# GpSimd issues the register-addressed transfers of an attention and expert kernel in place of SyncE

**Profile.** One profiled execution on the slowest core, in us unless ns is written; L12 is line 12 of the kernel. 1 busy time (PEld: TensorE's weight loads), 2 busy tenths in 40 slices (PEclk: granted clock), 3 DMA queues, 4 the chain that ended last, 5 costly groups with the idle time before them and its releaser, 6 DMA issues.

```text
span 2324.7 us, 36100 instructions
## 1 busy us (share of the span) xinstructions
PE 2125.5 (91%) x11458; PEld 1820.6 (78%) x11458; DVE 1440.3 (62%) x1738; ACT 1040.3 (45%) x1373; POOL 385.4 (17%) x211
## 2 busy tenths in 40 slices
PE   9998999999897899999988999999998899679976
PEld 7776887787797788777878988778788787458876
DVE  4665778865454557886546664888654466655445
ACT  3433655544244345554414444555433245653333
POOL 3552123430000003333000001344200000000000
PEclk9998999999998979999998997999999899989988
DMA  4212655532653745653266574555246367864633
GB/s 162 73 63 105 214 190 196 192 120 83 195 166 106 250 140 193 214 198 104 82 187 187 173 240 152 191 193 188 87 125 182 108 205 242 293 210 137 199 102 109
DMA packets 227883, 380.93 MB, mean 164 GB/s; under 512 B 82149, under 2 KB 147685, under 8 KB 225637
## 3 DMA queue, kind: packets, MB, share of 16 engines
q1 hardware_dynamic: 226532, 369.99, 49.0%
q0 software_dynamic: 1152, 8.39, 1.0%
HBM read 344.77 MB, written 33.55 MB: 163 GB/s over the span
## 4 chain that ended last, share of the span: by engine, by line
PE 55%; DVE 13%; issue 11%; ACT 8%; POOL 5%; DMA 4%; SPq 2%; ACTq 0%; DVEq 0%; POOLq 0%
PE banks L622 16%; PE banks L624 16%; PE banks L623 16%; DVE w_lo_t L1238 5%; ACT w_hi_t L975 3%; POOL scratch L574 3%; DMA raw<-in_adapter_w 3%; PE banks L730 2%; PE banks L731 2%; DVE row_max L1290 1%; DVE scratch L1286 1%; PE banks L748 1%; POOL scratch L576 1%; ACT scratch L1043 1%; DVE row_sum L1294 1%
## 5 line engine op out<-in xcount | busy, mean ns | idle before, releaser
L1238 DVE TENSOR_TENSOR w_lo_t<-raw,w_hi_t 128x1024 fp32r<-128x1024 f32 x576 | 743.8, 1312 | 109.5 <-ACT w_hi_t L975 93.6
L975 ACT ACTIVATE w_hi_t<-raw 128x1024 fp32r<-128x1024 f32 x576 | 593.7, 1054 | 338.9 <-PE banks L624 238.8
L622 PE MATMUL banks<-ha_hi,w_hi_t 128*128 128x512 f32 (+1 forms) x1536 | 569.4, 371 | 21.5 <-DVE ha_lo L1238 12.2
L624 PE MATMUL banks<-ha_hi,w_lo_t 128*128 128x512 f32 (+1 forms) x1536 | 560.5, 365 | 0.0
L623 PE MATMUL banks<-ha_lo,w_hi_t 128*128 128x512 f32 (+1 forms) x1536 | 560.4, 365 | 0.0
L622 PEld LDWEIGHTS banks<-ha_hi,w_hi_t 128*128 128x128 f32 x1536 | 294.5, 192 | 72.4 <-issue 23.0
L622 PE MATMUL banks<-yy,w_hi_t 128*128 (+1 forms) x768 | 268.9, 350 | 72.8 <-issue 63.4
L624 PEld LDWEIGHTS banks<-ha_hi,w_lo_t 128*128 128x128 f32 x1536 | 294.3, 192 | 40.9
L623 PEld LDWEIGHTS banks<-ha_lo,w_hi_t 128*128 128x128 f32 x1536 | 294.5, 192 | 38.4
L623 PE MATMUL banks<-yy,w_hi_t 128*128 (+1 forms) x768 | 264.5, 344 | 0.0
L624 PE MATMUL banks<-yy,w_lo_t 128*128 (+1 forms) x768 | 263.9, 344 | 0.0
(11 more groups left out here) (140 smaller groups left out, 2729.0 us busy)
## 6 DMA issues: line engine op xcount, KB each, us to landing
raw<-in_adapter_w SPq DMA_DIRECT2D x256, 512.0 KB, 4.4
raw<-in_w SPq DMA_DIRECT2D x192, 512.0 KB, 3.3
qk_land<-in_wq SPq DMA_DIRECT2D x32, 512.0 KB, 4.9
qk_land<-in_wk SPq DMA_DIRECT2D x32, 512.0 KB, 5.7
raw<-in_wv SPq DMA_DIRECT2D x32, 512.0 KB, 4.1
raw<-in_wo SPq DMA_DIRECT2D x32, 512.0 KB, 4.7
y_dram<-yy SPq DMA_DIRECT2D x32, 512.0 KB, 6.1
yy<-y_dram SPq DMA_DIRECT2D x32, 512.0 KB, 7.1
```

The costliest lines, as they stand in the source:

```text
L622: pe.matmul(dst, l_hi, r_hi, start=start, stop=False)
L624: return pe.matmul(dst, l_lo, r_hi, start=False, stop=stop)
L975: return act.activation(dst, src, ACT.Copy)
L1238: return dve.tensor_tensor(dst, src, hi.bitcast(F32), ALU.subtract)
```

**Old kernel.**

- time, median of 3 runs: 2326.43 us (2322.74 to 2327.55)
- the profiled execution: 2326.45 us, span 2324.7 us
- TensorE matmul busy: 2125.5 us (91%)
- VectorE, ScalarE, GpSimd busy: 62%, 45%, 17%
- SyncE's queue: 226532 packets, 369.99 MB
- GpSimd's queue (eight loads of `x_cols`): 1152 packets, 8.39 MB
- last shares of the third feed-forward part, VectorE's adds into xT: start at 1895.63 (m = 3) and 1907.03 (m = 7)
- stores at the end of a block: 48 of 128 KB, 64 of 32 KB in the last block: 4.3 and 1.5 us from issue to landing

**Computes.**

```python
# x: (32, 64, 1024) f32; every product is done in three passes of a split into a high and a low part
h = einsum('bct,bcd->bdt', x, mix_w[itok_B_0_15])          # 64x64 mixing matrix per batch
q, k, v = h @ Wq, h @ Wk, h @ Wv                            # 16 heads of 64, rotary on q and k
x = x + (causal_softmax(q k^T / 8) v) @ Wo
y = einsum('bij,bkj->bik', x, adapter_w[itok_B_1_14])       # 1024x1024 adapter per batch
score = softmax([y, strength_ratio(y)] @ gate_w + gate_b)   # 3 experts
j = top2(score) of the batch's first token; weights from top2 of every token, normalized
x = x + sum_i weight_i * (act_j(y @ w1[j] + b1[j]) @ w2[j] + b2[j])   # tanh, gelu, silu
```

**Patch.** The loads of the mixing matrices, the loads of y and x back into sorted slots, and the output's stores are issued by GpSimd instead of SyncE. GpSimd works out all eight addresses, or each one, before it waits. SyncE keeps the weights, the tokens, the constants and the stores of y and x to DRAM. GpSimd's program now has the stores of both halves of a block ahead of its wait for the first half's stores. A semaphore `slots_seen`, which nothing waits for, is added, and `ida` and `idm` change places.

```diff
@@ -356,24 +357,8 @@
                     p = slice(h * NP // 2, (h + 1) * NP // 2)
                     sp.dma_start(x_nat[:, p, :], x_pairs[blk, :, p, :]).then_inc(x_landed[h], 16)
-            def load_mix(blk, zeroed):
-
-                sp.wait_ge(mix_zeroed, zeroed)
-                for b in range(BB):
-                    a = sp.value_load(idm[0:1, bass.ds(blk * BB + b, 1)], min_val=0, max_val=15)
-                    h = b % 2
-                    sp.dma_start(mix[h * T:h * T + T, b // 2, h * T:h * T + T], mix_w[a, :, :])\
-                      .then_inc(mix_landed, 16)
-
-            def load_x(blk, zeroed):
-                load_tokens(blk)
-                load_mix(blk, zeroed)
-
-            sp.dma_start(idm[:, :], ids_mix).then_inc(ids_landed, 16)
             load_tokens(0)
             land(0, (0,))
-            sp.wait_ge(ids_landed, 16)
-            load_mix(0, 1)
             sp.dma_start(ida[:, :], ids_adapter).then_inc(const_landed, 16)
             sp.dma_start(cst[:, :], consts).then_inc(const_landed, 16)
             sp.dma_start(gw[:, :, :], gate_w).then_inc(const_landed, 16)
@@ -414,7 +399,7 @@
             sp.wait_ge(pt_done, 2 * NC)
             sp.wait_ge(vt_done, NC)
-            load_x(1, 2)
+            load_tokens(1)
             fill_wo(POS_O0, range(6, NWO), ids0)
             def save_y(k, b):
@@ -431,7 +416,6 @@
                 if not last:
                     mixw = sp.snap(i + 2)
                 k = Counts(sp, i, last)
-                saved = sp.snap(i * (16 * BB) + 16 * BB) if not last else (i + 1) * 16 * BB
                 if not last:
                     land(0, (0,))
@@ -481,65 +465,32 @@
                         save_y(k, BB - 2)
                     if f == (9 if last else 4):
                         save_y(k, BB - 1)
-                routed = held(k.i + 1)
-                ffn_fill(2 * NC - 2, gate=lambda: sp.wait_ge(spans_ready, routed))
-                slot = [sp.value_load(slots[0:1, b:b + 1], min_val=0, max_val=BB - 1) for b in range(BB)]
-                read = held(k.pos + (k.f0 + NC))
-
-                def y_read():
-                    sp.wait_ge(y_saved, saved)
-                    sp.wait_ge(gemm_done, read)
-
-                ffn_fill(2 * NC - 1, gate=y_read)
-                for b in range(BB):
-                    sp.dma_start(yy[:, :, bass.ds(slot[b], 1), :, :].bitcast(F32).rearrange("p c o u t -> p c (o u t)"),
-                                 y_dram[:, :, b, :, :].rearrange("p c u t -> p c (u t)")).then_inc(y_sorted, 16)
-                for m in range(NC):
-                    done = shared(k, NC + m)
-                    ffn_fill(2 * NC + m)
+                ffn_fill(2 * NC - 2)
+                ffn_fill(2 * NC - 1)
+
+                def save_x(m, done):
                     sp.wait_ge(drained[m % 2], done)
                     sp.dma_start(x_dram[:, m, :, :], xT[:, m, :].rearrange("p (b t) -> p b t", b=BB))\
                       .then_inc(x_saved, 16)
-                ffn_fill(3 * NC)
-                ffn_fill(3 * NC + 1, gate=lambda: sp.wait_ge(x_saved, saved))
-                for b in range(BB):
-                    sp.dma_start(xT[:, :, bass.ds(slot[b] * T, T)], x_dram[:, :, b, :]).then_inc(x_sorted, 16)
-                for f in range(3 * NC + 2, 4 * NC):
+
+                for m in range(NC):
+                    done = shared(k, NC + m)
+                    ffn_fill(2 * NC + m, gate=lambda: save_x(m, done))
+                for f in range(3 * NC, 4 * NC):
                     ffn_fill(f)
                 for x2j in (4, 5):
                     with sp.Fori(0, NC // RING) as g:
                         for f in range(RING):
                             ffn_fill(x2j * NC + f, g)
-                def store(first, n, h):
-
-                    for b in range(BB):
-                        sp.dma_start(out[i, :, first:first + n, b * T:b * T + T],
-                                     xT[:, first:first + n, bass.ds(slot[b] * T, T)]).then_inc(out_stored[h], 16)
-
                 if not last:
                     with sp.If(i < NBLK - 2):
                         sp.wait_ge(act_lo, k.act + NE * NC)
                         blk = nc.s_assert_within(i + 2, 2, NBLK - 1, skip_runtime_bounds_check_because=
                                                  "the branch is taken only where i + 2 is a block")
-                        load_x(blk, i + 3)
-                    ids = first_ids(i + 1)
-                    for h in range(2):
-                        fill_wo(k.pos + POS_O, range(h * RING, h * RING + 3), ids)
-                        done = [shared(k, 5 * NC + h * HC + HC - 2 + j) for j in range(2)]
-
-                        def half_shared():
-                            sp.wait_ge(drained[0], done[0])
-                            sp.wait_ge(drained[1], done[1])
-
-                        fill_wo(k.pos + POS_O, (h * RING + 3,), ids, half_shared)
-                        store(h * HC, HC, h)
-                    fill_wo(k.pos + POS_O, range(8, NWO), ids)
-                else:
-                    for m in range(NC):
-                        sp.wait_ge(drained[m % 2], shared(k, 5 * NC + m))
-                        store(m, 1, m // HC)
+                        load_tokens(blk)
+                    fill_wo(k.pos + POS_O, range(NWO), first_ids(i + 1))
             with sp.Fori(0, NBLK - 1) as i:
                 iteration(i, False)
@@ -551,6 +502,19 @@
             pool.memset(mix, 0.0).then_inc(mix_zeroed, 1)
             pool.memset(warm, 0.0).then_inc(warm_zeroed, 1)
             pool.memset(gw_two[:, :, :].bitcast(F32), 0.0).then_inc(gw_zeroed, 1)
+
+            pool.dma_start(idm[:, :], ids_mix).then_inc(ids_landed, 16)
+            pool.wait_ge(ids_landed, 16)
+
+            def load_mix(blk, zeroed):
+
+                to = [(mix[b % 2 * T:b % 2 * T + T, b // 2, b % 2 * T:b % 2 * T + T],
+                       pool.value_load(idm[0:1, bass.ds(blk * BB + b, 1)], min_val=0, max_val=15))
+                      for b in range(BB)]
+                for b, (dst, a) in enumerate(to):
+                    if b == 0:
+                        pool.wait_ge(mix_zeroed, zeroed)
+                    pool.dma_start(dst, mix_w[a, :, :]).then_inc(mix_landed, 16)
             def take(j, slab, pos, s):
@@ -579,6 +543,7 @@
                 pool.memset(mix, 0.0).then_inc(mix_zeroed, 1)
+            load_mix(0, 1)
             for j in range(2):
                 take(j, 0, j, j)
             for h in range(2):
@@ -590,6 +555,7 @@
                 softmax(m)
             softmax(NC - 1)
             zero_mix()
+            load_mix(1, 2)
             def iteration(i, last):
                 k = Counts(pool, i, last)
@@ -602,7 +568,52 @@
                             softmax(k.slab + (m - 1))
                     softmax(k.slab + (NC - 1))
                     zero_mix()
-                if not last:
+                    with pool.If(i < NBLK - 2):
+                        blk = nc.s_assert_within(i + 2, 2, NBLK - 1, skip_runtime_bounds_check_because=
+                                                 "the branch is taken only where i + 2 is a block")
+                        load_mix(blk, i + 3)
+
+                def held(value):
+
+                    return value if isinstance(value, int) else pool.snap(pool.compute_val(value))
+
+                def shared(f):
+
+                    return held(k.use[f % 2] + (k.fuse[f % 2] + f // 2 + 2))
+
+                routed, read = held(k.i + 1), held(k.pos + (k.f0 + NC))
+                saved = held(k.i * (16 * BB) + 16 * BB)
+                pool.wait_ge(spans_ready, routed)
+                pool.sem_inc(slots_seen, 1)
+                slot = [pool.value_load(slots[0:1, b:b + 1], min_val=0, max_val=BB - 1) for b in range(BB)]
+
+                for b in range(BB):
+                    to = yy[:, :, bass.ds(slot[b], 1), :, :].bitcast(F32).rearrange("p c o u t -> p c (o u t)")
+                    if b == 0:
+                        pool.wait_ge(y_saved, saved)
+                        pool.wait_ge(gemm_done, read)
+                    pool.dma_start(to, y_dram[:, :, b, :, :].rearrange("p c u t -> p c (u t)")).then_inc(y_sorted, 16)
+                for b in range(BB):
+                    to = xT[:, :, bass.ds(slot[b] * T, T)]
+                    if b == 0:
+                        pool.wait_ge(x_saved, saved)
+                    pool.dma_start(to, x_dram[:, :, b, :]).then_inc(x_sorted, 16)
+
+                def store(first, n, h, done):
+
+                    for b in range(BB):
+                        kept = xT[:, first:first + n, bass.ds(slot[b] * T, T)]
+                        if b == 0:
+                            for j, count in done:
+                                pool.wait_ge(drained[j], count)
+                        pool.dma_start(out[i, :, first:first + n, b * T:b * T + T], kept).then_inc(out_stored[h], 16)
+
+                if last:
+                    for m in range(NC):
```

(7 more changed lines are left out.)

**Effect.** Change in run time: +1.1%.

The kernel after takes 2351.27 us (median of 4 runs, 2347.07 to 2354.14) against 2326.39 before: 24.9 us slower, ratio 1.0108 (95% interval 1.0088 to 1.0128). The profiled executions have spans of 2351.2 and 2324.7 us, 26.5 apart. VectorE does the same work in both, so its landmarks in the two timelines tell where the time went.

What follows compares the result with a forecast made beforehand. The prediction took TensorE to bound the kernel, with store issue and the next x's load ending the waits where the change acts. Third change 8, end 9 and start 2 sum to 19 us, about 2346 us, range 2325 to 2385.

Steps and rivals of the forecast that it cites:

- The end: Last block's 64 stores: issue alone sets the end; GpSimd needs 40 us against SyncE's 30.59, so plus 9 us.
- 0.62 had been taken: End of the kernel: assumed GpSimd issue time in us for each of the last 64 stores, against 0.48 on SyncE.
- The changes of block: Next x issued only after both halves' stores: net 0 at the first two changes, plus 8 us at the third.
- the 7 us that the feed-forward part gains: First two changes: feed-forward ends about 7 us earlier with GpSimd loading the mixing matrices, but the gain is not kept.
- not 9: Changes of block: eight 128 KB stores on GpSimd, 1.1 us each likely, make 9 us of issue before next x.
- The start: Start of the kernel: GpSimd reads ids and issues eight loads one after the other, which may cost 2 us.
- the sorted loads: Loads into sorted slots: tens of microseconds of slack; late only if cost goes by pieces, 4 us a load.
- the price of a store by its pieces of 256 bytes: Changes of block: a 128 KB store, cut into 512 pieces, takes GpSimd 0.6 to 2.1 us to issue, 1.1 likely.

**Why the prediction was right on the total and wrong on one term.**

The kernel took 2351.27 us; 2346 had been forecast (8 + 9 + 2 = 19 on 2326.4 gives 2345.4), in a range of 2325 to 2385. The direction and the size held, but one of the three terms was far too small, another was met for only half of its reason, and a gain that nobody had listed paid for part of the error. Two causes carry the loss: a start that is 17.2 us late, and a load of the next x that stands behind stores in GpSimd's program. With the first block's mixing matrices issued by SyncE again the kernel took 17.6 us less, and with that load moved forward 21.9 less. Together this is more than the 24.9 us lost, because the change also gains time elsewhere; no run undoes both. Lag means by how much VectorE's same instruction starts later than in the kernel before; a share is its add of an expert's product into x, a Wo sum its add of a Wo product into the next x.

- **The end: 9 forecast, 9.7 measured, and half of it for the reason given.** The forecast said that the issue of the last block's 64 stores alone sets the end. Issue went from 0.48 to 0.55 us a store (0.62 had been taken, which no row showed), 4.7 us in all; most of the other 5 us stands between the last issue and the end of the span (7.0 against 2.3 us), which was not foreseen. With the last block's stores put back on SyncE alone, that gap was 2.3 us again and the stores filled 30.59 us again, at 2346.37 us in all; 5.0 us were lost anew since SyncE read its slot numbers late. What fills the longer gap was not seen; no data moves in its last 6 us.
- **The changes of block came out in size as forecast: net 0, net 0 and +8; measured +0.5, -0.1 and +7.9.** The forecast said that x would be issued only after both halves of the stores, and that this would eat the 7 us that the feed-forward part gains when SyncE no longer loads mixing matrices there. It did: at the first change the lag fell by 6.0 us to 10.96 and rose again to 17.50. At the second the gain was 3.1 us and not 7, and 3.0 were lost again. This order is one of the two main causes of the loss. With the load of x moved between the two halves of the stores, and nothing else changed, the kernel took 2329.36 us, 21.9 less. Two sizes in that step were off, in opposite directions: eight stores took 5.94 us to issue, not 9, and the pause of TensorE was followed by a low clock (mean 0.62 in the 8.5 us after the third pause), so that from the first Wo sum to the eighth 48.0 us passed there instead of 46.9. The forecast had no clock in it.
- **The start was the step that failed: "may cost 2", measured 17.2.** This is the other main cause. GpSimd's chain of id load (5.70 us to land), eight register loads and eight issues brought the first mixing product to 21.29 us from 15.82: 5.5 us, not 2. Worse, the warm-up that keeps TensorE busy ends at 15.4 us. It had bridged the wait before (0.43 us idle); now TensorE idled for 5.85 us and ran at a granted clock of 0.50 (1.2 GHz) until about 47 us. The Trainium skill, page "TensorE: Matmul & The Clock Gate", section "What's actually happening", says that the throttled state is the default and that activity releases it; this trace agrees, with 1.00 before the gap and 0.50 after it. With a longer warm-up, and the matrices as late as ever, the clock stayed at 1.00 and the lag at the first row maximum (VectorE's first softmax step, right after the first mixing and scores) was 5.1 us instead of 17.2, in an execution of 2329.96 us; the median was 2339.39, 11.9 less. With the first eight matrices issued by SyncE again the median was 2333.72, 17.6 less, though in the one execution profiled (2344.75 us) the clock fell all the same after a pause of 1.21 us.
- **A gain was missed: 7.1 us in the second block.** The forecast looked at the sorted loads only for their landing, which indeed had slack. Their place in SyncE's queue had a price in that block: 8.87 us for the reload of x, and a pause of TensorE of 5.09 us just behind it, against 1.95 at the same place after. The lag fell by 4.5 us there; where the other 2.6 came from was not traced.

So the sum was 17.2 at the start, +0.4 over the changes of the first two blocks, -7.1 in block 2, +7.9 at the third change, +9.7 at the end, and -1.7 in the rest: 26.4 of the 26.5 by which the profiled spans differ, where 2 + 8 + 9 had been forecast. That the total came near is luck: the error of 15 us at the start met the missed gain, and not each step held.

**What to carry to other kernels.**

When transfers move to another engine's queue, the new program order matters more than the price of an issue: a load that others wait for must not stand behind stores that wait for the last result. A warm-up is cut to the wait that it bridges; whoever lengthens that wait has to lengthen the warm-up too, or pays the wait and then the low clock on top. And a queue that feeds weights can gain from a foreign transfer taken out of it, but, as far as these traces show, only where pieces are used up faster than its gaps allow: here in one block of four.

**What had not been expected of the hardware.**

- GpSimd's issues are not slower throughout. Eight stores of 128 KB took it 5.94 to 5.97 us at the three changes of block, against 4.92 to 9.28 on SyncE, and eight loads of 512 KB into sorted slots 7.04 to 7.08 us, against 12.75 to 13.17. Small transfers went the other way (0.55 against 0.48 us for 32 KB). And what is issued sooner did not land sooner: such a load of 512 KB took a median of 12.0 us from issue to landing, against 7.1 when SyncE issued it. The Trainium skill, page "DMA: Bandwidth & Descriptors", section "Issuing engine by pattern", calls the path of SyncE generally faster; this trace agrees for the issue of the small transfers and the landing of the large loads, and not for the issue of the large loads.
- The same 381 MB travelled in 136,774 packets instead of 227,883, and those under 512 bytes fell from 82,149 to 14,594. The forecast had scaled the price of a store by its pieces of 256 bytes (0.6 to 2.1 us); 0.74 us was measured for 512 pieces and 0.55 for 128, so the price did not grow in proportion to them.
- A pause of 1.21 us of TensorE preceded a fall of the granted clock to 0.50 in one execution, while five pauses of 1.8 us later in the kernel before left it at 1.00. What decides between the two is not shown.
